# Loads straight from the inputs in place of staged DRAM copies, with the batch sorted on TensorE's column tiles

## The diff under test

The staged copies and their tensors go. Each load reads the input itself, with one DMA for each of the tile's two batches: xb and x1 in halves of 64 rows, cf in eight DMAs of 32 rows and half the columns, cn in four. The loads of cn and x1 are issued by ScalarE. cT is kept with the batch apart. The gate sums put batch and tile pair on the four column tiles, so four sorting products suffice where there were eight, and one transpose where there were ten products; ScalarE then spreads the columns with eight instructions in place of two. warp_dram is written with a repeated part, so that two loads of wb suffice in place of four.

```diff
@@ SyncE's loads
-            if x_staged(t):
-                e.wait_ge(S_["x_tiles"], 32 * (t.chunk - 2))
-                e.dma_start(xb[:, :], x_tiles[t.first]).then_inc(S_["x_in"], 16)
-                return
             for b in range(2):
-                e.dma_start(xb[b * S2:(b + 1) * S2, :], tokens(x, t, b)).then_inc(S_["x_in"], 16)
+                e.dma_start(xb[HALF[b], :], tokens(x, t)[b]).then_inc(S_["x_in"], 16)
...
             e.wait_ge(S_["cT"], t.done(1))
-            e.wait_ge(S_["c_tiles"], 48 * (t.chunk - 1))
-            rows = c_tiles[t.first][0:P, :].rearrange("(q s) (k g f) -> g s k q f", s=SQ, g=P // SQ, f=SQ)
+            rows = tokens(ctx_in, t).rearrange("b (q s) (k g f) -> g b s k q f", s=SQ, g=P // SQ, f=SQ)
             for g in range(P // SQ):
-                e.dma_start(cf[g * SQ:(g + 1) * SQ, :].rearrange("s (k q f) -> s k q f", k=EC, f=SQ), rows[g]).then_inc(S_["cz_in"], 16)
+                for b in range(2):
+                    e.dma_start(cf[g * SQ:(g + 1) * SQ, b * E // 2:(b + 1) * E // 2].rearrange("s (k q f) -> s k q f", k=EC, f=SQ), rows[g, b]).then_inc(S_["cz_in"], 16)
...
-            e.wait_ge(S_["warp_out"], t.dma(4))
+            e.wait_ge(S_["warp_out"], 2 * t.dma(4))
+            for par in range(2):
+                row = warp_dram[t.chunk, :].rearrange("(k n r i) -> k n r i", k=3, n=4, r=2)[par:par + 2, t.p, par, :]
+                e.dma_start(wb[par * DH:(par + 1) * DH, :, :, :].rearrange("p b c s -> p (b c s)"),
+                            row.unsqueeze(0).broadcast_to([DH, 2, HC * S2])).then_inc(S_["wb_in"], 16)
+
+        def cn_load(e, t):
+            if t.has(1):
+                e.wait_ge(S_["vc"], t.done(1))
+                e.wait_ge(S_["st_mm"], t.done(1))
+            to = cn[:, :].rearrange("p (c r d) -> p r c d", r=2, d=DH)
+            rows = tokens(ctx_in, t).rearrange("b s (c r d) -> r b s c d", r=2, d=DH)
             for par in range(2):
                 for b in range(2):
...
+                    e.dma_start(to[HALF[par ^ b], par], rows[par, b]).then_inc(S_["cn_in"], 16)
@@ ScalarE
-        def act_stage_c(e, g):
-            if g > 2:
-                e.wait_ge(S_["c_tiles"], 48 * (g - 2))
-            at = slice(g * S2, (g + 1) * S2)
-            src = ctx_in[:, at, :].rearrange("(p b) s e -> b p s e", b=2)
-            for k in range(3):
-                e.dma_start(c_tiles[4 * g:4 * g + 4, k * S2:(k + 1) * S2, :], src[k % 2]).then_inc(S_["c_tiles"], 16)
-
-        def act_stage_x(e, g):
-            if g > 3:
-                e.wait_ge(S_["x_tiles"], 32 * (g - 3))
-            src = x[:, g * S2:(g + 1) * S2, :].rearrange("(p b) s e -> b p s e", b=2)
-            for k in range(2):
-                e.dma_start(x_tiles[4 * g:4 * g + 4, k * S2:(k + 1) * S2, :], src[k]).then_inc(S_["x_tiles"], 16)
...
-            g = (u + 3) // 4
-            if u % 4 == 1 and 4 * g < NT:
-                act_stage_x(e, g)
-                act_stage_c(e, g)
...
             if t0.live(NT):
                 act_xh(e, t0)
+            if t6.live(NT):
+                cn_load(e, t6)
...
                 act_h_hi(e, t9, 1)
+            if t6.live(NT):
+                x1_load(e, t6)
@@ TensorE
                 for c in range(EC):
-                    for two in range(2):
-                        for part, src in enumerate((xT, cT)):
-                            at = 32 * (2 * two + part)
-                            first = t.slot - 3 + 2 * two
-                            i = e.matmul(gates(t)[0][at:at + 32, :].rearrange("p (t s) -> p t s", t=2), gT[:, part * EC + c, :],
-                                         src[:, first:first + 2, c, :], start=(c == 0), stop=(c == EC - 1))
+                    for part in range(2):
+                        for b in range(2):
+                            for two in range(2):
+                                at = 32 * (2 * b + two)
+                                tiles = slice(t.slot - 3 + 2 * two, t.slot - 1 + 2 * two)
+                                src = cT[:, tiles, b, c, :] if part else xT[:, tiles, c, HALF[b]]
+                                i = e.matmul(gates(t)[0][at:at + 32, :].rearrange("p (t s) -> p t s", t=2), gT[:, part * EC + c, :],
+                                             src, start=(c + part == 0), stop=(c + part == EC))
...
-                        for b in range(2):
-                            i = e.matmul(out_rows, pick[:, k, b, at], gpart[:, k, HALF[b]], start=(k + b == 0), stop=(k + b == 2))
+                        i = e.matmul(out_rows, pick[:, k, at], gpart[:, k, :], start=(k == 0), stop=(k == 1))
...
+                e.transpose(RT, rows[:, :, :].rearrange("p n s -> p (n s)"), ident[:, :]).then_inc(S_["row_T"], 1)
```

More of the change, by code:

```diff
@@ L96, in mlstm_fp4_ffn, with tokens @@
     xh_dram = nc.dram_tensor("xh_dram", [2, P, E], F32, kind="Internal").ap()
[L97 to L103, removed]
+    warp_dram = nc.dram_tensor("warp_dram", [NT // 4, 3 * QR * S2], F32, kind="Internal").ap()
+    def tokens(dram, t):
+        return dram[2 * t.p:2 * t.p + 2, t.chunk * S2:(t.chunk + 1) * S2, :]
     with ExitStack() as stack:
@@ L116, in mlstm_fp4_ffn @@
         ident = sb("ident", [P, P])
-        pick = sb("pick", [P, 2, 2, 3 * GR])
+        pick = sb("pick", [P, 2, 3 * GR])
         mhalf = sb("mhalf", [P, NH])
@@ L133, in mlstm_fp4_ffn @@
         xT = sb("xT", [P, 8, EC, P])
-        cT = sb("cT", [P, 8, EC, P])
-        gpart = sb("gpart", [P, 2, P])
+        cT = sb("cT", [P, 8, 2, EC, S2])
+        gpart = sb("gpart", [P, 2, S2])
         f_abs = sb("f_abs", [GR, S2]); f_exp = sb("f_exp", [GR, S2]); f_log = sb("f_log", [GR, S2]); f_neg = sb("f_neg", [GR, S2])
@@ L197, in mlstm_fp4_ffn @@
         g_v = wb[0:32, :, :, :].rearrange("p b c s -> p (b c s)")
-        spot = [uc[:, 0, 0:24], uc[:, 0, 24:48]]
+        spot = [[uc[:, 2 * b + two, 0:24] for two in range(2)] for b in range(2)]
         SQ = 32
@@ L252, in gates @@
             bank = R2 if t.first < 8 else DOWN
-            return bank[:, 0:2 * P], bank[:, 2 * P:2 * P + S2], bank[0:GR, 2 * P + S2:3 * P]
+            return bank[:, 0:P], bank[:, 2 * P:2 * P + S2], bank[0:GR, 2 * P + S2:3 * P]
         RT = R2[:, 3 * P:4 * P]
@@ L275, in mlstm_fp4_ffn @@
             "w_am", "w_wm", "w_row", "w_top", "w_all", "w_pw", "w_ws", "w_wi", "w_xn", "w_zb", "w_z", "w_t", "w_q", "w_qs", "w_tr", "w_hi", "w_lo",
-            "x_in", "c_in", "cn_in", "x_tiles", "c_tiles", "mb_in", "wb_in", "max_out", "warp_out",
+            "x_in", "c_in", "cn_in", "mb_in", "wb_in", "max_out", "warp_out",
             "ln1", "ln1_rs", "ln1_nb", "xh", "x_T", "c_T", "xT", "cT", "cz_in", "xh_out", "xz_in",
@@ L299, in mlstm_fp4_ffn @@
         s_h_lo, s_hqT, s_down = ([S_[f"{k}{n}"] for n in range(NP)] for k in ("h_lo", "hqT", "down"))
[L301 to L314, removed]
         W_SRC = [lambda b: w_gate[b * P:(b + 1) * P, :], lambda b: w_up[b * P:(b + 1) * P, :],
@@ L340, in sp_stored, with x1_load @@
             for b in range(2):
-                e.dma_start(tokens(out, t, b), ob[t.parity][b * S2:(b + 1) * S2, :]).then_inc(s_stored[t.parity], 16)
-        def sp_x1_in(e, t):
+                e.dma_start(tokens(out, t)[b], ob[t.parity][HALF[b], :]).then_inc(s_stored[t.parity], 16)
+        def x1_load(e, t):
             if t.at_start(2):
@@ L349, in sp_x1_in @@
                 e.wait_ge(S_["out"], t.done(4))
-            if x_staged(t):
-                e.wait_ge(S_["x_tiles"], 32 * (t.chunk - 2))
-                e.dma_start(x1[t.slot % 4][:, :], x_tiles[t.first]).then_inc(s_x1_in[t.slot % 4], 16)
-                return
             for b in range(2):
-                e.dma_start(x1[t.slot % 4][b * S2:(b + 1) * S2, :], tokens(x, t, b)).then_inc(s_x1_in[t.slot % 4], 16)
+                e.dma_start(x1[t.slot % 4][HALF[b], :], tokens(x, t)[b]).then_inc(s_x1_in[t.slot % 4], 16)
         def sp_hqT(e, t, n):
@@ L369, in sp_x_in @@
                 for b in range(2):
-                    e.dma_start(xin(t)[b * S2:(b + 1) * S2, :], tokens(x, t, b)).then_inc(S_["x_in"], 16)
+                    e.dma_start(xin(t)[HALF[b], :], tokens(x, t)[b]).then_inc(S_["x_in"], 16)
                 return
@@ L401, in sp_c_in @@
                 for b in range(2):
-                    e.dma_start(cf[b * S2:(b + 1) * S2, :], tokens(ctx_in, t, b)).then_inc(S_["c_in"], 16)
+                    e.dma_start(cf[HALF[b], :], tokens(ctx_in, t)[b]).then_inc(S_["c_in"], 16)
                 return
             e.wait_ge(S_["cT"], t.done(1))
-            e.wait_ge(S_["c_tiles"], 48 * (t.chunk - 1))
-            rows = c_tiles[t.first][0:P, :].rearrange("(q s) (k g f) -> g s k q f", s=SQ, g=P // SQ, f=SQ)
+            rows = tokens(ctx_in, t).rearrange("b (q s) (k g f) -> g b s k q f", s=SQ, g=P // SQ, f=SQ)
             for g in range(P // SQ):
-                e.dma_start(cf[g * SQ:(g + 1) * SQ, :].rearrange("s (k q f) -> s k q f", k=EC, f=SQ), rows[g]).then_inc(S_["cz_in"], 16)
+                for b in range(2):
```

(79 more changed lines are left out.)

## The computation

```python
def reference(x, ctx, ig_w, ig_b, fg_w, fg_b, norm_w, w_gate, w_up, w_down):
    q = layernorm(x); k = v = ctx
    gate_in = concat([q, k, v])                  # (B, S, 3E)
    ig = (gate_in @ ig_w.T + ig_b).transpose(0, 2, 1)
    fg = (gate_in @ fg_w.T + fg_b).transpose(0, 2, 1)
    log_f_cum = cumsum(log_sigmoid(fg))
    log_D = where(tril, log_f_cum[..., :, None] - log_f_cum[..., None, :] + ig[:, :, None, :], -inf)
    m = max(log_D, -1); D = exp(log_D - m)
    C = (qh @ kh.T) / sqrt(64) * D
    h = (C / (maximum(abs(sum(C, -1)), exp(-m)) + 1e-6)) @ vh
    x = x + headwise_layernorm(h) * norm_w
    z = layernorm(x)                             # q4: FP4 with a scale for each 16 values
    hh = silu(q4(z) @ q4(w_gate).T) * (q4(z) @ q4(w_up).T)
    return x + q4(hh) @ q4(w_down).T
```

## The kernel as it stood

| | us or share |
|---|---|
| time, median of 3 runs (lowest to highest) | 2228.14 (2226.66 to 2230.83) |
| the profiled execution: its time | 2230.32 |
| the profiled execution: its span | 2228.6 |
| TensorE matmul busy | 1752.1 (79%) |
| VectorE busy | 1811.8 (81%) |
| ScalarE busy | 1154.4 (52%) |
| GpSimd busy | 1220.3 (55%) |
| DMA queue q1 / q10, share of 16 engines | 48.6% / 3.8% |
| mean granted clock of TensorE | 0.902 |

### Its profile

How to read it: one execution, slowest core, us unless ns; L and a number is a source line. 1 busy time by engine, 2 the same in 40 slices (tenths; PEclk the granted TensorE clock), 3 DMA queues, 4 the chain that set the end, 5 groups by cost and what they waited for, 6 DMA issues and landing times. The chain is left out here.

```text
span 2228.6 us, 46871 instructions
## 1 busy us (share of the span) xinstructions
PE 1752.1 (79%) x16113; PEld 912.3 (41%) x16113; DVE 1811.8 (81%) x3327; ACT 1154.4 (52%) x2602; POOL 1220.3 (55%) x1260
## 2 busy tenths in 40 slices
PE   4444887869879696887869878686987869989998
PEld 3322443434434343443434444343443434444443
DVE  7953986959789695986969689595987959999996
ACT  7643553545555363563645456363554645655542
POOL 7843654636456463654546465463654646666663
PEclk8566988989989898998989989898999989999999
DMA  6395545546455564646545465554645545554333
GB/s 185 90 116 78 127 105 132 122 112 122 120 124 119 128 123 110 136 113 131 120 117 124 112 132 117 126 126 115 132 109 125 122 123 121 117 119 86 88 77 63
DMA packets 647726, 259.86 MB, mean 117 GB/s; under 512 B 581248, under 2 KB 603264, under 8 KB 646944
## 3 DMA queue, kind: packets, MB, share of 16 engines
q1 hardware_dynamic: 646672, 221.21, 48.6%
q10 hardware_dynamic: 816, 35.65, 3.8%
HBM read 159.22 MB, written 67.37 MB: 102 GB/s over the span
## 5 line engine op out<-in xcount | busy, mean ns | idle before, releaser
L592 PE MATMUL bank<-wgTh,xqT 128*128 128x512 f16 (+1 forms) x1536 | 579.7, 377 | 165.0 <-DMA xqT<-xqs 107.0
L592 PE MATMUL bank<-wuTh,xqT 128*128 128x512 f16 (+1 forms) x1536 | 578.0, 376 | 0.0
L1224 POOL TENSOR_TENSOR stage<-stage,hs 128x512 f32<-128x512 f32 (+1 forms) x192 | 213.4, 1111 | 304.4 <-DVE stage L1443 303.1
L592 PEld LDWEIGHTS bank<-wgTh,xqT 128*128 128x128 f16 x1536 | 155.0, 101 | 351.3 <-DMA xqT<-xqs 97.4
L592 PE MATMUL bank<-wgTl,xqT 128*128 128x512 f16 (+1 forms) x768 | 288.9, 376 | 0.0
L592 PE MATMUL bank<-wuTl,xqT 128*128 128x512 f16 (+1 forms) x768 | 288.2, 375 | 0.0
L748 PE MATMUL bank<-wdTh,work 128*128 128x512 f16 x704 | 269.8, 383 | 23.1 <-DMA work<-stage 22.6
L749 PE MATMUL bank<-wdTl,work 128*128 128x512 f16 x704 | 268.6, 382 | 0.0
L750 PE MATMUL bank<-wdTh,work 128*128 128x512 f16 x704 | 268.4, 381 | 0.0
L1279 POOL TENSOR_TENSOR stage<-stage,hinv 128x512 f32<-128x512 f32 (+1 forms) x192 | 210.5, 1109 | 30.7 <-DVE hinv L1542 24.1
L592 PEld LDWEIGHTS bank<-wuTh,xqT 128*128 128x128 f16 x1536 | 155.5, 101 | 154.4 <-issue 19.0
(11 more groups left out here) (215 smaller groups left out, 3978.2 us busy)
## 6 DMA issues: line engine op xcount, KB each, us to landing
wb<-warp_dram SPq DMA_DIRECT2D x256, 64.0 KB, 2.9
mb_D<-max_dram SPq DMA_DIRECT2D x128, 128.0 KB, 3.2
out_dram<-ob SPq DMA_DIRECT2D x128, 128.0 KB, 2.4
cn<-c_tiles SPq DMA_DIRECT2D x112, 128.0 KB, 2.9
xh_dram<-xb SPq DMA_DIRECT2D x55, 256.0 KB, 2.4
xzb<-xh_dram SPq DMA_DIRECT2D x220, 64.0 KB, 2.5
cf<-c_tiles SPq DMA_DIRECT2D x220, 64.0 KB, 2.5
xb<-x_tiles SPq DMA_DIRECT2D x52, 256.0 KB, 2.7
```

The lines of the kernel that those rows point to most:

```text
L592: i = e.matmul(o[:, 0:width], x, w[:, c, n0:n0 + width], start=first and k < 2, stop=last and k >= 4)
L1224: e.tensor_tensor(blocks(hx[:, n0:n0 + w]), blocks(hx[:, n0:n0 + w]), per_block(hs2[:, n0 // BLOCK:(n0 + w) // BLOCK]), ALU.mult).then_inc ...
```

## Timing with the edit

Faster: a run takes 9.0% less time than it did.

The kernel takes 2028.35 us after the change (median; 2027.31 to 2030.12 in 4 runs), against 2228.81 us before beside it: a ratio of 0.9102, 95% interval 0.9086 to 0.9117. It is 200.5 us faster. The profiled execution's span is 2025.6 us.

A forecast was written before the change was run, and what follows sets the result against it. VectorE was taken to set the pace, busy 27.26 of 27.58 us in a plain turn and itself waiting in the slow ones. Sum: 2228 - 233 - 10 + 22 = 2007, stated as 2008 us, range 1975 to 2070.

The forecast's parts named there:

- The main cause: In twelve steady turns DRAM-to-DRAM copies stall SyncE's wb issues; removing them saves 19.45 us each, 233 us, all on the path.
- The start: The two bursts of copies ahead of the steady turns: removing them may add about 10 us of gain.
- ScalarE's new work: ScalarE takes four cn and two x1 issues, 3.7 us a turn; 0.4 us for each of 54 turns on the path, 22 us.
- about a microsecond each: Gate sums, shorter sorting and the single transpose, once in four turns: about a microsecond each, not counted.
- SyncE's queue: On SyncE cf becomes eight issues, but wb becomes two and cn and x1 leave, which nearly cancels.

## Afterwards

### Why the prediction was right, and where a step missed

**The main cause.** The copies from DRAM to DRAM held up the loads behind them, and taking them away made the kernel faster. With the same five copies a quad put back beside the new loads, read by nobody, it took 2232.8 us instead of 2028.35: 204.5 us for twelve bursts. The prediction named this mechanism and put it on the path, from the one turn in four that took 46.95 us where the next took 27.50. That was right: VectorE, busy for nearly the whole of a plain turn, stood idle for 22 us of a long one, 14.1 of them for cf, so the stall was the kernel's own time. The size was right as well: 12 x 19.45 = 233 us, and the kernel before shows 27.50 us for the same place of a quad once no copies are left. One reading was wrong: the prediction had the loads of cn and cf both stand in the queue behind wb. That holds for cf; cn is issued ahead of wb, whose issues begin at 1255.36, and GpSimd waited 19.0 us for it all the same:

```profile
1254.01 1.24 SPq L459 DMA_DIRECT2D cn<-c_tiles  x2
```

So the copies held up DMAs that had been issued already, not only the issues behind them.

**Why 2.6 MB could stop the queues.** The prediction did not say. From 1270 to 1275 us of the kernel before, the trace has this (packets, MB, share of 16 engines):

```profile
DMA packets 54, 0.55 MB, mean 110 GB/s; under 512 B 24, under 2 KB 46, under 8 KB 46
...
q10 hardware_dynamic: 12, 0.52, 24.2%
```

In 5 us one copy passed, in eight long packets (54 less 46), so about 64 KB each, on 24.2% of 16 engines, or 3.9. The other engines had next to nothing to do (q1 held 1.8%), while SyncE's four issues of wb took 23.28 us. The copy's outermost dimension is 4 tiles. With sixteen groups of tokens outermost and pieces of 8 KB, the same bytes cost about 1.8 us a burst instead of 17; with 4 tiles outermost and pieces of only 2 KB they cost 24 us. The Trainium skill says it on the page "DMA: Bandwidth & Descriptors", section "Why a DMA increments its semaphore by 16 and not by 1": a DMA uses the largest number of engines up to 16 that divides the slowest dimension of both its sides. By that rule a copy of 4 tiles uses four engines, and the trace agrees with 3.9. The Trainium skill, on the same page, section "Queues, rings and completion order", has each engine take turns between the queues packet by packet. The runs agree as far as they go: with 2 KB pieces and four tiles outermost the other queue's eight issues of cf took 7.78 us, with pieces of about 64 KB 26.56.

**The start: undersized.** The prediction put "about 10" us on the two bursts ahead of the steady turns. The first steady turn in both traces begins 32.6 us earlier (287.06 against 319.62). Before, ScalarE issued copies at 112 and 151 us (three, then five), and right behind them SyncE's four issues of cn took 12.01 us, and later one transpose 13.62 and the next 10.81. With the copies put back in the twelve turns alone, and not in the start, that turn still begins at 287.89 us, so it was not the steady copies that delayed it. The gain lies in the two turns that hold these bursts: from one xqT to the next they took 51.61 and 61.75 us before and take 30.61 and 50.35 after. If the bursts made all of it they were worth 16 us each on the mean, nearly as much as one in the steady part; a share of the other edits in these 32.6 us was not tested.

**ScalarE's new work: undersized.** This is the step that failed. The prediction put 0.4 us a turn, 22 us in all, on the six DMA issues that move to ScalarE, and counted nothing for the work done once in four turns. From the first steady turn to the end the span fell from 1909.0 us (2228.6 - 319.62) to 1738.5 (2025.6 - 287.06), by 170.4, where 233 were to be had: 63 us came back. Two things on ScalarE account for much of it. Four issues of cn, 2.57 us, stand ahead of two pieces of work for which VectorE waits; issued by SyncE instead, the kernel took 1992.03 us. And eight instructions that spread the columns, where there were two, stand between those two pieces in one turn of four; moved into a gap in which ScalarE was idle, it took 2001.09 us. The prediction had named the place of the cn issues, but it left out everything done once in four turns as "about a microsecond each" and never looked at the columns: it did not ask who waits behind them.

How the 63 us come about is followed only in part. Over the twelve quads (287.06 to 1716.74 us) VectorE stands idle for 86.8 us. Before (319.62 to 1918.65) it was idle for 42.9 us outside the twelve long turns, so about 47 would be left without the stall (an estimate, with 0.3 us for each plain turn in their place). The change thus adds about 40 us of waiting. Moving cn takes 28 us of idle time away and moving the columns 35, together more than 40, so the two gains of 36 and 27 us probably overlap; that they sum to 63 proves nothing. The other 21 us or so are instructions of VectorE that last longer; their cause stays open.

**SyncE's queue: right.** The eight issues of cf take about 6 us of the queue where four took 2.65, and xb takes two issues where it took one; wb, cn and x1 take about 3 us less, and VectorE's long waits for cf are gone.

**The sum.** 2228 - 233 - 33 + 63 = 2025: this is the profiled span taken apart (2025.6 us; 2028.35 was the median time), since the 63 is what the other terms leave over. The prediction's 2008 came near partly by luck, as two misses partly cancel: the start gave 23 us more than put down, ScalarE's side took 41 more.

### What to carry to other kernels

Look at how many DMA engines a copy uses before looking at its bytes: here large copies with 4 tiles outermost kept 3.9 of 16 engines busy, and eight small loads in the other queue took 26.56 us to issue. Where such a copy is needed, try a dimension of 16 outermost: here 17 us a burst became about 1.8. When work moves to an engine with slack, ask which instruction of the busiest engine waits behind the place where it lands: taking 2.57 us of issues, or eight small instructions once in four turns, out of such a place gave 36 and 27 us.

### What was not expected of the hardware

The stall of the copies showed in another queue than theirs: in the trace before, it is 23.28 us on SyncE for the issue of four small loads, with a mean DMA share of 0.30 meanwhile. Cutting the long packets into 2 KB ones on the same four engines did not shorten the stall but moved it from SyncE's queue to ScalarE's, where the engine's own work stood still for 15.53 and 10.08 us, and the kernel got slower (2315.07 us) than with the long packets (2232.8 us).
